# A transformer layer with fp4 feed-forward on one core: row sums from a column of ones, score banks in turn, an earlier root table, and plain fp32 scores for the first batch

## The chip, the core and the metric

The kernel runs on one core of a Trainium2 chip. The metric is the time of the device in microseconds (us), the median of several runs. Beside the runs there is one profiled execution, whose span (first to last instruction) and instruction times are read here.

## The reference, cut to what matters

```python
x = L0_attn_x                                  # (2, 1024, 128) fp32
xn = _layernorm(x, axis=-1)
# attention, causal, one head of 128, two batches
q = relu(xn @ Wq + bq);  k = relu(xn @ Wk + bk);  v = relu(xn @ Wv + bv)
e = einsum('bqd,bkd->bqk', q, k) / sqrt(128) - 10000 * causal
e = exp(e - max(e, axis=-1));  attn = e / sum(e, axis=-1)
attention = relu(einsum('bqk,bkd->bqd', attn, v) @ Wo + bo)
# feed-forward; fp4_linear rounds both operands to fp4 in blocks of 16
h = silu(fp4_linear(xn, w_gate)) * fp4_linear(xn, w_up)     # 352 wide
return x + attention + fp4_linear(h, w_down)
```

## The kernel before, in words

The 2048 rows of x are 16 tiles of 128 rows, in four chunks of four tiles; each batch has eight tiles. Position p in a list `order` says which tile is treated p-th: the first eight positions are batch 0, in order; the other eight are batch 1 (tiles 8, 11, 15, 14, 13, 12, 10, 9).

All work is written by hand as one list of calls for each engine, and semaphores join the lists. A call that must wait holds up all that stands behind it on its engine. TensorE (PE) makes products into PSUM; ScalarE (ACT) copies banks out, takes exponentials, tanh and the step `magic` of the fp4 rounding; VectorE (DVE) takes maxima, Newton steps for 1/sqrt(variance), the rounding sums and products; GpSimd (POOL) scales blocks for the rounding and adds outputs; SyncE (SP) starts most transfers.

The work of a chunk: `layer_norm` of its tiles; `fill_qkv("xnT")` transposes them; `fill_qkv` of qT, kT, vT makes the projections; `vo` multiplies v by Wo. At a position p: `score(p)` makes up to 1024 columns of scores in the two-bank tile `scores`, `row_max(p)` (DVE), `exp(p)` (ACT) with the accumulator giving `row_sum`, `turn_p` transposes the exponentials, `attend(p)` multiplies them with `v_wo` (one product a key tile), and `empty_z(p)` scales that by `row_inv`. `invert_sum(p)` (L866) makes `row_inv` out of `row_sum`. Feed-forward of tile j: `gate_up(j)`, `tanh`, `gate_h`, `up_h`, `max_h`, block scales, `normalise`, `magic`, `add_magic`, `take_magic`, `dequantise`, `turn_h`, `down(j)`.

Three PSUM banks `shared` are handed out in turn after the table `fills`: the n-th fill takes bank n % 3, and waits until fill n - 3 has been copied out. `gate`, `up` and `magic_bank` have one bank each, so `gate_up(j)` waits until `up_h(j - 1)` is done.

A product in fp32 is one call and two PE instructions (one call of `pe.matmul` on fp32). `split_product` (L1008) makes it out of three fp32r products, from a high part and a rest of each operand. Before, `score` does this from position 4 on (`split_scores_from`), and every `gate_up` does. A score of at most 128 columns is a plain product in any case.

At the start PE runs products without use (`keep_busy`, L1050), so that it isn't idle before the first real ones: 17 ahead of `gram`, 12 in `bridge`, 6 behind xnT. `gram` and `sum_bound` make a bound on the scores. If it doesn't hold, all is computed again by a slow path; with these inputs that path isn't taken.

Of the kernel before, what the change touches and what calls it, by code (L numbers as in the profile page):

```python
# [21 lines left out]
ALU = mybir.AluOpType  # L22
# [7 lines left out]
P = 128  # L30
# [9 lines left out]
WARM_UP = 17  # L40
# [8 lines left out]
def layer_kernel(nc, x, wq, bq, wk, bk, wv, bv, wo, bo, w_gate, w_up, w_down, out):  # L49
# [19 lines left out]
    split_scores_from = 4  # L69
# [7 lines left out]
    def halves(p):  # L77
        return -(-keys_of(p) // 4)


    fills = [
# [11 lines left out]
        ("down", 13), ("hT", 15), ("z", 15), ("down", 14), ("down", 15),  # L93
# [10 lines left out]
        ("x", 0), ("w", 0), ("w", 1), ("w", 2), ("x", 1), ("h", 0), ("h", 1), ("h", 2), ("x", 2), ("h", 3),  # L104
        ("x", 3), ("h", 4), ("h", 5), ("h", 6), ("h", 7), ("h", 8), ("h", 9), ("h", 10), ("h", 11), ("h", 12),
# [6 lines left out]
    highs = [("kT", 0), ("qT", 1), ("kT", 1), ("wgT", 0), ("wuT", 0), ("kT", 2), ("qT", 2), ("kT", 3), ("qT", 3)]  # L112
    lows = [("k", 0), ("q", 1), ("k", 1)]
    pool_lows = [("k", 2), ("q", 2), ("k", 3), ("q", 3)]
# [3 lines left out]
    pool_outs = [0, 2, 1, 4, 3, 5, 6, 7, 8, 11, 12, 10, 13, 9]  # L118
    dve_outs = []
    fused_outs = [14, 15]  # L120
    act_outs = [14]
# [3 lines left out]
    out_order = [0, 2, 1, 4, 3, 5, 6, 7, 8, 11, 12, 10, 13, 9, 14, 15]  # L125
# [14 lines left out]
    with ExitStack() as ctx:  # L140
# [51 lines left out]
        v_wo = sb("v_wo", [P, tiles, d])  # L192
# [68 lines left out]
        ones_ready = sem("ones_ready")  # L261
        gram_squared = sem("gram_squared")
# [35 lines left out]
        def normed(engine, c):  # L298
            own = range(c * PER_CHUNK, (c + 1) * PER_CHUNK)
# [68 lines left out]
        def _(sp):  # L368
# [14 lines left out]
            load_bias(bv_col, bv)  # L383
            load_x(2)
# [16 lines left out]
        def _(pool):  # L401
# [102 lines left out]
            pool.memset(ones[:, :], 1.0).then_inc(ones_ready, 1)  # L504
            def square_biases():
# [4 lines left out]
            low_attn("qT"); low_attn("kT"); square_biases(); bound_scores(); low_attn("vT"); normalise(x_quant, 0)  # L510
            normalise(w_quant, 0); normalise(w_quant, 1); normalise(w_quant, 2); dequantise(x_quant, 0)
            normalise(x_quant, 1); dequantise(w_quant, 0); dequantise(w_quant, 1); low_xq(0); dequantise(w_quant, 2)
            dequantise(x_quant, 1); low_xq(1); normalise(h_quant, 0); dequantise(h_quant, 0); normalise(h_quant, 1)
            low_xn(2); normalise(x_quant, 2); normalise(h_quant, 2); dequantise(h_quant, 1); add_out(0)
            normalise(x_quant, 3); normalise(h_quant, 3); dequantise(h_quant, 2); low_xn(3); low_qk("k", 2)
            low_qk("q", 2); dequantise(h_quant, 3); normalise(h_quant, 4); dequantise(x_quant, 2); add_out(2)
            dequantise(x_quant, 3); normalise(h_quant, 5); low_xq(2); dequantise(h_quant, 4); low_qk("k", 3)
            dequantise(h_quant, 5); normalise(h_quant, 6); low_qk("q", 3); normalise(h_quant, 7)
            dequantise(h_quant, 6); low_xq(3); add_out(1); add_out(4); add_out(3); normalise(h_quant, 8)
            dequantise(h_quant, 7); add_out(5); add_out(6); dequantise(h_quant, 8); normalise(h_quant, 9)  # L520
            normalise(h_quant, 10); dequantise(h_quant, 9); add_out(7); add_out(8); dequantise(h_quant, 10)
# [454 lines left out]
        def _(pe):  # L976
# [91 lines left out]
            def score(p):  # L1068
# [13 lines left out]
                if p >= 1:  # L1082
                    after(exp_done, p)
# [135 lines left out]
```

## Time and profile before

| what | value |
|---|---|
| median of 3 runs | 104.17 us (104.17 to 104.53) |
| the profiled execution's own time | 103.79 us |
| its span | 102.0 us |
| PE busy | 95.8 us (94%), 681 instructions |
| PE weight loads busy | 85.2 us (84%) |
| DVE busy | 87.0 us (85%), 293 instructions |
| ACT busy | 79.3 us (78%), 192 instructions |
| POOL busy | 61.8 us (61%), 94 instructions |
| PE's share of the chain that ended last | 78% |

The profiled execution took 0.4 us less than the median of the runs; its own time has 1.8 us outside its span. PE instructions overlap (the next starts while one is still draining), so what an instruction costs PE in a stream is the distance from its start to the start of the next, not its length.

### The profile page before, as it was taken

How to read it: one execution, taken by the hardware profiler on the slowest of the kernel's cores; microseconds unless marked ns; L12 is line 12 of the kernel's file. 1: busy time of each engine (PE TensorE's matmuls, PEld its weight loads, DVE VectorE, ACT ScalarE, POOL GpSimd, SP SyncE). 2: the span in 40 equal slices, each digit the busy share in tenths (PEclk: the TensorE clock that was granted, in tenths of full speed). 3: DMA queues.
4: the chain of work that ended last, by engine and by line, in shares of the span. 5: the costliest groups of instructions: out<-in, count | busy, mean ns of one | idle time of the engine just before them, and what ended most of it. 6: DMA issues, size and time to landing. Idle time of an engine off the chain costs nothing.

```text
span 102.0 us, 2258 instructions
## 1 busy us (share of the span) xinstructions
PE 95.8 (94%) x681; PEld 85.2 (84%) x681; DVE 87.0 (85%) x293; ACT 79.3 (78%) x192; POOL 61.8 (61%) x94
## 2 busy tenths in 40 slices
PE   0999999998999999999999999999999999999980
PEld 0787546867999898999998999899999999999970
DVE  1699979999998998999899798799996997997731
ACT  0569999999788999999994977797765586588830
POOL 6042696856507068389898789889286044494340
PEclk9999999999999999999999999999999999999999
DMA  2993000000000000000001000021001000000023
GB/s 75 308 261 109 3 0 0 10 0 0 0 0 0 0 6 0 0 20 6 0 3 35 3 0 0 0 68 46 21 0 51 0 0 6 0 26 0 6 75 87
DMA packets 6510, 3.12 MB, mean 31 GB/s; under 512 B 929, under 2 KB 6497, under 8 KB 6497
## 3 DMA queue, kind: packets, MB, share of 16 engines
q1 hardware_dynamic: 5168, 2.23, 7.7%
q10 hardware_dynamic: 1328, 0.74, 2.4%
q8 instruction: 6, 0.10, 0.5%
q14 instruction: 8, 0.06, 0.2%
HBM read 1.92 MB, written 1.05 MB: 29 GB/s over the span
## 4 chain that ended last, share of the span: by engine, by line
PE 78%; ACT 14%; issue 2%; POOL 1%; DVE 0%; DVEq 0%; POOLq 0%; ACTq 0%
PE shared L1123 15%; PE shared L1005 15%; PE shared L1138 11%; PE gate L1052 4%; PE scores L1014 4%; PE scores L1016 3%; PE scores L1015 3%; PE gate L1014 3%; PE up L1015 3%; PE gate L1015 3%; PE up L1014 3%; PE up L1016 3%; PE gate L1016 3%; ACT p_sb L628 2%; PE shared L1029 2%
## 5 line engine op out<-in xcount | busy, mean ns | idle before, releaser
L456 POOL TENSOR_TENSOR h_q<-h_round,h_stat 128x352 f32<-128x352 f32 x15 | 12.0, 802 | 13.5 <-DVE h_round L792 13.5
L1123 PE MATMUL shared<-v_wo,p_T 128*128 128x128 f32 x144 | 18.7, 276 | 0.0
L1123 PEld LDWEIGHTS shared<-v_wo,p_T 128*128 128x128 f32 x144 | 17.3, 192 | 0.2 <-ACT p_T L543 0.2
L448 POOL TENSOR_TENSOR h_norm<-h_sb,h_stat 128x352 f32<-128x352 f32 x15 | 11.8, 787 | 4.3 <-DVE h_stat L780 4.0
L628 ACT ACTIVATE p_sb<-scores,neg_max 128x128 f32<-128x128 f32 (+7 forms) x16 | 11.9, 745 | 2.0 <-DVE neg_max L827 2.0
L827 DVE TENSOR_REDUCE neg_max<-scores 128x1 f32<-128x128 f32 (+7 forms) x16 | 12.0, 750 | 1.5 <-PE scores L1093 1.5
L1138 PE MATMUL shared<-w_T,h_T 128*128 128x128 f32 (+1 forms) x96 | 12.9, 276 | 0.0
L1138 PEld LDWEIGHTS shared<-w_T,h_T 128*128 128x128 f32 (+1 forms) x96 | 11.8, 191 | 0.0
L543 ACT ACTIVATE p_T<-shared 128x512 f32<-128x512 f32 (+3 forms) x24 | 11.5, 494 | 0.3
L1005 PE MATMUL shared<-ident,p_sb 128*128 128x128 f32 x72 | 11.2, 274 | 0.2 <-DVE v_wo L847 0.2
L872 DVE SCALAR_TENSOR_TENSOR gated<-tanh_g,gate 128x352 f32<-128x352 f32 x16 | 8.2, 515 | 3.4 <-ACT tanh_g L621 2.9
L1005 PEld LDWEIGHTS shared<-ident,p_sb 128*128 128x128 f32 x72 | 8.3, 141 | 1.6 <-ACT p_sb L628 0.9
L543 ACT ACTIVATE h_T<-shared 128x384 f32<-128x384 f32 x16 | 7.9, 493 | 2.1 <-PE shared L1005 2.0
L621 ACT ACTIVATE tanh_g<-gate 128x352 f32<-128x352 f32 x16 | 7.5, 470 | 2.3 <-PE up L1016 2.3
L543 ACT ACTIVATE z_sb<-shared,row_inv 128x128 f32<-128x128 f32 x16 | 5.8, 372 | 4.1 <-PE shared L1123 3.6
L787 DVE SCALAR_TENSOR_TENSOR h_round<-magic_bank,h_norm 128x352 f32<-128x352 f32 x16 | 8.2, 513 | 0.8 <-ACT magic_bank L551 0.7
L1052 PE MATMUL gate<-ident,ident_bf 128*128 128x256 bf16 x35 | 6.4, 355 | 2.5 <-POOL mask L440 2.5
L551 ACT ACTIVATE magic_bank<-h_norm 128x352 fp32r<-128x352 f32 x16 | 7.7, 479 | 1.1 <-POOL h_norm L448 0.7
L879 DVE TENSOR_TENSOR h_sb<-up,gated 128x352 f32<-128x352 f32 x16 | 8.2, 514 | 0.1
L714 DVE TENSOR_REDUCE h_amax<-h_sb 128x22 f32<-128x352 f32 x16 | 8.1, 507 | 0.0
L462 POOL TENSOR_TENSOR z_sb<-z_sb,x_ffn 128x128 f32<-128x128 f32 x14 | 6.2, 456 | 3.0 <-DVE x_ffn L833 2.0
L792 DVE SCALAR_TENSOR_TENSOR h_round<-magic_bank,h_round 128x352 f32<-128x352 f32 x16 | 7.9, 496 | 0.0
(152 smaller groups left out, 279.2 us busy)
## 6 DMA issues: line engine op xcount, KB each, us to landing
out_dram<-z_sb SPq DMA_DIRECT2D x15, 64.0 KB, 1.6
x_sb<-in_L_attn_x_dram SPq DMA_DIRECT2D x3, 256.0 KB, 3.5
w_raw<-in_L_ffn_w_down_dram ACTq DMA_DIRECT2D x1, 176.0 KB, 3.6
x_sb<-in_L_attn_x_dram SPq DMA_DIRECT2D x1, 128.0 KB, 2.3
x_sb<-in_L_attn_x_dram ACTq DMA_DIRECT2D x1, 128.0 KB, 2.6
w_raw<-in_L_ffn_w_gate_dram ACTq DMA_DIRECT2D x1, 128.0 KB, 3.4
w_raw<-in_L_ffn_w_up_dram ACTq DMA_DIRECT2D x1, 128.0 KB, 3.4
wq_sb<-in_L_attn_Wq_dram SPq DMA_DIRECT2D x1, 64.0 KB, 3.6
```

The costliest lines, as they stand in the source:

```text
L448: pool.tensor_tensor(by_block(q.norm[j]), by_block(q.src[j]), spread(q.stat[j][2], n), ALU.mult).then_inc(q.normed_done, 1)
L456: pool.tensor_tensor(by_block(q.q[j]), by_block(q.rounded[j]), spread(q.stat[j][3], n), ALU.mult).then_inc(q.quantised_done, 1)
L543: act.activation(dst, shared[n % 3][:, src], func, **kw).then_inc(bank_copied, 1)
L628: act.activation(p_sb[:, p % 2, :width], scores[:, :width], ACT.Exp, bias=neg_max[:, p:p + 1], scale=1.0, accum_out=row_sum[:, p:p + 1]).t ...
L827: dve.tensor_reduce(neg_max[:, i:i + 1], scores[:, :keys_of(i) * P], AX.X, ALU.max, negate=True).then_inc(max_done, 1)
L1005: last = pe.transpose(out_bank[:, k * P:(k + 1) * P], src[:, k * P:(k + 1) * P], ident[:, :])
L1014: pe.matmul(dst, a_low, b_high, start=True, stop=False)
L1015: pe.matmul(dst, a_high, b_low, start=False, stop=False)
L1016: return pe.matmul(dst, a_high, b_high, start=False, stop=stop)
L1052: pe.matmul(gate[:, :2 * P], ident_bf[:, :], ident[:, :].bitcast(BF16), start=True, stop=True)
L1123: mm = pe.matmul(z_bank[:, :d], p_T[:, p % 2, k * P:(k + 1) * P], v_wo[:, order[p] // per_batch * per_batch + k, :], start=(k == 0), stop= ...
L1138: mm = pe.matmul(down_bank[:, :d], h_T[:rows, j % 2, k * P:(k + 1) * P], w_T[:rows, 2, k * P:(k + 1) * P], start=(k == 0), stop=(k == k_pa ...
```

## The change

- `exp` gives no sum any more. `v_wo` gets a column of ones at column 128 of each key tile (rows of 132 columns; POOL sets the ones at the start), `attend` multiplies 129 columns in place of 128, and `invert_sum(p)` reads column 128 of the PSUM bank, so it waits for `attend(p)` in place of `exp(p)`.
- `score(p)` of up to 512 columns uses bank p % 2 of `scores` alone, and waits for the exponential of the last position that used a bank of its own.
- The transfers of the last third of w_up and of w_down go from ACT's queue to SP's, behind the biases. ACT's first table load stands behind them before.
- Scores are split from position 8 on in place of 4. The rests of k and q of batch 0 go from DVE to POOL, where they are still made, though no product reads them.
- PE's idle products: 14, 3 and 6 in place of 17, 12 and 6; `sum_bound` stands behind xnT.
- All lists are written in another order, and tile 9's output goes through ACT's queue in place of tile 14's.

```diff
-WARM_UP = 17
+WARM_UP = 14
-    split_scores_from = 4
+    split_scores_from = 8
+    def column_of(p):
+        return CHUNK * (p % 2) if halves(p) == 1 else 0
+    def banks_of(p):
+        return {0, 1} if halves(p) == 2 else {p % 2}
+    def last_before(p):
+        return max([q for q in range(p) if banks_of(q) & banks_of(p)], default=-1)
-    lows = [("k", 0), ("q", 1), ("k", 1)]
-    pool_lows = [("k", 2), ("q", 2), ("k", 3), ("q", 3)]
+    lows = []
+    pool_lows = [("k", 0), ("q", 1), ("k", 1), ("k", 2), ("q", 2), ("q", 3), ("k", 3)]
-        v_wo = sb("v_wo", [P, tiles, d])
+        v_wo = sb("v_wo", [P, tiles, d + 4])
+            sp.dma_start(w_raw[0:last_part, 1, whole:padded], w_up[whole:inner, :]).then_inc(ffn_weights_loaded[1], 16)
+            sp.dma_start(w_raw[:, 2, 0:inner], w_down).then_inc(ffn_weights_loaded[2], 16)
             load_x(2)
+            pool.memset(v_wo[:, :, d:d + 1], 1.0).then_inc(sum_column_ready, 1)
-            act.dma_start(w_raw[:, 2, 0:inner], w_down).then_inc(ffn_weights_loaded[2], 16)
-               scale=1.0, accum_out=row_sum[:, p:p + 1]).then_inc(exp_done, 1)
+               scale=1.0).then_inc(exp_done, 1)
             def invert_sum(p):
-                dve.wait_ge(exp_done, p + 1)
-                dve.reciprocal(row_inv[:, p:p + 1], row_sum[:, p:p + 1]).then_inc(sum_inverted, 1)
+                n = place[("z", p)]
+                dve.wait_ge(bank_filled, n + 1)
+                dve.reciprocal(row_inv[:, p:p + 1], shared[n % 3][:, d:d + 1]).then_inc(sum_inverted, 1)
             def bridge():
-                pe.wait_ge(root_done, 1)
-                keep_busy(5)
-                pe.wait_ge(rstd_steps[0], 3)
-                keep_busy(4)
-                pe.wait_ge(rstd_steps[0], 5)
                 keep_busy(3)
             def score(p):
-                if p >= 1:
-                    after(exp_done, p)
+                if last_before(p) >= 0:
+                    after(exp_done, last_before(p) + 1)
             def attend(p):
-                    mm = pe.matmul(z_bank[:, :d], p_T[:, p % 2, k * P:(k + 1) * P],
-                                   v_wo[:, order[p] // per_batch * per_batch + k, :], start=(k == 0),
+                    mm = pe.matmul(z_bank[:, :d + 1], p_T[:, p % 2, k * P:(k + 1) * P],
+                                   v_wo[:, order[p] // per_batch * per_batch + k, :d + 1], start=(k == 0),
...
-            load_root_table()
-            take_root(0); high_attn("qT"); high_attn("kT"); take_root(1); empty_gram(); load_exp_table()
+            load_root_table()
+            take_root(0); high_attn("qT"); high_attn("kT"); take_root(1); load_exp_table(); empty_gram()
```

On ACT, at the start of the program (`root` is the square root of the variances of tiles 0 to 3), before:

```order
L532 DMA w_raw<-in_L_ffn_w_up_dram 128x2x128
L534 DMA w_raw<-in_L_ffn_w_up_dram 96x128
L535 DMA w_raw<-in_L_ffn_w_down_dram 128x352
L579 ACT_TABLE_LOAD
L579 ACTIVATE no_use<-eps_col 128x1
```

and in the changed kernel:

```order
L549 DMA w_raw<-in_L_ffn_w_up_dram 128x2x128
L600 ACT_TABLE_LOAD
L600 ACTIVATE no_use<-eps_col 128x1
L595 ACTIVATE root<-mean_var,eps_col 128x4
```

Two transfers are gone from ahead of the table load; behind it nothing has moved there.

On PE, from the scores of position 3 (512 columns) to those of position 4 (512 and 128 columns), before:

```order
L1013 MATMUL scores<-k_T,q_T 128x512
L1093 MATMUL scores<-mask,ident_bf 128x128
L1005 MATMUL shared<-ident,p_sb 128x128 x3
L1005 MATMUL shared<-ident,w_q 128x128 x3
L1123 MATMUL shared<-v_wo,p_T 128x128 x2
L1014 MATMUL scores<-k_high,q_low 128x512
L1015 MATMUL scores<-k_low,q_high 128x512
L1016 MATMUL scores<-k_high,q_high 128x512
L1013 MATMUL scores<-k_T,q_T 128x128
```

and in the changed kernel:

```order
L1036 MATMUL scores<-k_T,q_T 128x512
L1123 MATMUL scores<-mask,ident_bf 128x128
L1028 MATMUL shared<-ident,w_q 128x128 x3
L1052 MATMUL shared<-wo_sb,v_T 128x128 x4
L1028 MATMUL shared<-ident,p_sb 128x128 x3
L1154 MATMUL shared<-v_wo,p_T 128x129 x2
L1028 MATMUL shared<-ident,x_norm 128x128 x4
L1036 MATMUL scores<-k_T,q_T 128x512
L1036 MATMUL scores<-k_T,q_T 128x128
```

The same work stands ahead of position 4's scores in both; what has moved there are `vo` of chunk 1 and the transposes of xq (from ahead of position 3's scores to behind them), and one plain product stands where three stood.

On DVE, up to the product of gate and up of tile 1 (`h_sb`), before:

```order
L780 RECIPROCAL h_stat<-h_stat 128x22
L760 SCALAR_TENSOR_TENSOR newton<-newton,var_eps 128x8
L868 RECIPROCAL row_inv<-row_sum 128x1
L872 SCALAR_TENSOR_TENSOR gated<-tanh_g,gate 128x352
L762 SCALAR_TENSOR_TENSOR rstd<-newton,rstd 128x8
L879 TENSOR_TENSOR h_sb<-up,gated 128x352
```

and in the changed kernel:

```order
L802 RECIPROCAL h_stat<-h_stat 128x22
L736 TENSOR_REDUCE x_stat<-xn 128x32
L895 SCALAR_TENSOR_TENSOR gated<-tanh_g,gate 128x352
L891 RECIPROCAL row_inv<-shared 128x1
L793 TENSOR_SCALAR x_stat<-x_stat 128x32
L797 TENSOR_SCALAR x_stat<-x_stat 128x32
L802 RECIPROCAL x_stat<-x_stat 128x32
L902 TENSOR_TENSOR h_sb<-up,gated 128x352
```

`row_inv` (of position 4) now reads a `shared` bank, so this row waits for `attend(4)`, and behind it stand x's block scales and inverse, and then `h_sb` of tile 1.

## Rows read from the trace of the kernel before

**Rows 1.** Windows; us, then PE, weight loads, DVE, ACT, POOL busy (instructions), PEclk, DMA

```profile
9.55:23.82 14.27, 13.45 (x70) 8.45 (x69) 13.65 (x46) 14.27 (x36) 10.62 (x15) 1.00 0.01 2
...
23.82:99.05 75.23, 75.22 (x570) 71.00 (x570) 66.58 (x208) 60.20 (x143) 47.95 (x61) 1.00 0.04 13
```

**Rows 2.** Chain that ended last, whole core: start us, us, what

```profile
22.89 0.80 ACT p_sb L628 x2
...
23.69 0.14 issue
...
97.70 1.35 PE shared L1138 x12
...
99.08 0.30 DVE z_sb L839
```

**Rows 3.** Timeline, head, all engines: start us, us, engine, line, op, operands

```profile
2.31 0.45 ACTq L532 DMA_DIRECT2D w_raw<-in_L_ffn_w_up_dram  x1
...
3.78 1.28 ACT L579 ACT_TABLE_LOAD   x1 [3.78 <-issue]
...
3.88 0.36 DVE L727 BATCH_NORM_AGGREGATE mean_var<-stats 128x2 f32<-128x6 f32 x4
...
6.15 0.23 DVE L727 BATCH_NORM_AGGREGATE mean_var<-stats 128x2 f32<-128x6 f32 x2
...
6.47 0.30 ACT L574 ACTIVATE root<-mean_var,eps_col 128x4 f32<-128x4 f32 x1 [0.43 <-DVE mean_var L727]
...
6.87 0.18 DVE L745 RECIPROCAL rstd<-root 128x4 f32<-128x4 f32 x1
...
7.16 0.28 ACT L649 ACTIVATE squares<-shared 128x128 f32<-128x128 f32 x1 [0.39 <-PE shared L1147]
...
7.49 0.85 DVE L888 TENSOR_SCALAR xn<-x_sb,mean_var,rstd 128x128 f32<-128x128 f32 x3
...
7.81 1.28 ACT L583 ACT_TABLE_LOAD   x1
...
9.55 0.58 ACT L543 ACTIVATE xn_T<-shared 128x512 f32<-128x512 f32 x1
```

**Rows 4.** Timeline, PE alone, the idle products of the head

```profile
2.46 3.81 PE L1052 MATMUL gate<-ident,ident_bf 128*128 128x256 bf16 x17 [2.46 <-POOL mask L440]
...
6.92 1.77 PE L1052 MATMUL gate<-ident,ident_bf 128*128 128x256 bf16 x12
```

**Rows 5.** Timeline, ACT, 14 to 22 us

```profile
14.32 0.37 ACT L628 ACTIVATE p_sb<-scores,neg_max 128x128 f32<-128x128 f32 x1
...
14.66 0.69 ACT L543 ACTIVATE v_T<-shared,bv_col 128x512 f32<-128x512 f32 x1
...
20.75 0.60 ACT L542 ACTIVATE xq_high<-shared 128x512 fp32r<-128x512 f32 x1
...
21.72 0.50 ACT L543 ACTIVATE w_T<-shared 128x384 f32<-128x384 f32 x1
```

**Rows 6.** Timeline, PE, scores of positions 3 (plain) and 5 (split)

```profile
20.88 1.05 PE L1013 MATMUL scores<-k_T,q_T 128*128 128x512 f32 x2
...
21.76 0.22 PE L1093 MATMUL scores<-mask,ident_bf 128*128 128x128 bf16 x1
...
28.54 0.47 PE L1014 MATMUL scores<-k_high,q_low 128*128 128x512 f32 x1
...
28.85 0.39 PE L1015 MATMUL scores<-k_low,q_high 128*128 128x512 f32 x1
...
29.31 0.28 PE L1014 MATMUL scores<-k_high,q_low 128*128 128x256 f32 x1
...
29.67 0.23 PE L1093 MATMUL scores<-mask,ident_bf 128*128 128x128 bf16 x1
```

**Rows 7.** Timeline, POOL, the rest of x's first chunk

```profile
22.37 1.28 POOL L474 TENSOR_TENSOR xq_low<-xq_T,xq_high 128x512 fp32r<-128x512 f32 x1
```

**Rows 8.** Costliest groups: line engine op operands xcount | busy, mean ns

```profile
L879 DVE TENSOR_TENSOR h_sb<-up,gated 128x352 f32<-128x352 f32 x16 | 8.2, 514 | 0.1
```

More of the change, by code:

```diff
@@ L296, in __init__, with normed @@
                 self.quantised_done = sem(f"{kind}_quantised_done")
-        def normed(engine, c):
-            own = range(c * PER_CHUNK, (c + 1) * PER_CHUNK)
+        def normed(engine, c, own=None):
+            own = own or range(c * PER_CHUNK, (c + 1) * PER_CHUNK)
             by_act = [act_norms.index(t) + 1 for t in own if t in act_norms]
@@ L525, in _ @@
+            dequantise(h_quant, 14); add_out(11); add_out(12); add_out(10); add_out(13); add_out(9)
             redo_all(pool, pool_redo)
@@ L543, in empty, with empty_half @@
                 act.activation(dst, shared[n % 3][:, src], func, **kw).then_inc(bank_copied, 1)
+            def empty_half(key):
+                first = 0 if key == "xnTa" else 2 * P
+                empty((key, 0), xn_T[:, 0, first:first + 2 * P], slice(0, 2 * P))
             def magic(q, j):
@@ L627, in exp @@
                     act.wait_ge(bank_filled, max(place[(f"pT{h}", p - 2)] for h in range(halves(p - 2))) + 1)
-                act.activation(p_sb[:, p % 2, :width], scores[:, :width], ACT.Exp, bias=neg_max[:, p:p + 1],
-                               scale=1.0, accum_out=row_sum[:, p:p + 1]).then_inc(exp_done, 1)
+                act.activation(p_sb[:, p % 2, :width], scores[:, column_of(p):column_of(p) + width], ACT.Exp, bias=neg_max[:, p:p + 1],
+                               scale=1.0).then_inc(exp_done, 1)
             def empty_p(p, h):
@@ L826, in row_max @@
                 dve.wait_ge(scores_done, i + 1)
[L827 removed]
+                dve.tensor_reduce(neg_max[:, i:i + 1], scores[:, column_of(i):column_of(i) + keys_of(i) * P], AX.X, ALU.max,
                                   negate=True).then_inc(max_done, 1)
@@ L952, in dve_tile @@
+            take_magic(h_quant, 13); up_h(15); add_magic(h_quant, 14); max_h(15); block_scales(h_quant, 15)
+            block_inverse(h_quant, 15); invert_sum(12); normalise(h_quant, 15); invert_sum(13)
+            take_magic(h_quant, 14); add_ffn(11); add_ffn(12); add_magic(h_quant, 15); take_magic(h_quant, 15)
+            invert_sum(14); dequantise(h_quant, 15); add_ffn(13); invert_sum(15); add_down(14); add_down(15)
+            add_ffn(14); add_ffn(15)
             def dve_tile(batch, t, n):
@@ L1033, in fill_qkv @@
                     after(attn_weights_loaded[kind], 16)
-                    copied(("xnT", c))
+                    halved = ("xnT", c) not in copy_place
+                    copied(("xnTa" if halved else "xnT", c))
                     w = {"qT": wq_sb, "kT": wk_sb, "vT": wv_sb}[kind]
@@ L1041, in fill_qkv @@
                                            xn_T[:, c % 2, :], xn_high[:, c % 2, :], xn_low[:, c % 2, :], True, True)
+                    elif halved:
+                        own_bank = bank((kind, c))
+                        pe.matmul(own_bank[:, :2 * P], w[:, :], xn_T[:, c % 2, :2 * P], start=True, stop=True)
+                        copied(("xnTb", c))
+                        mm = pe.matmul(own_bank[:, 2 * P:], w[:, :], xn_T[:, c % 2, 2 * P:], start=True, stop=True)
                     else:
@@ L1044, in fill_qkv, with fill_half @@
                     mm.then_inc(bank_filled, 1)
+            def fill_half(key):
+                first = 0 if key == "xnTa" else 2
+                normed(pe, 0, range(first, first + 2))
+                transposes((key, 0), xn[:, first * P:(first + 2) * P], 2)
             def fill_xq(c):
@@ L1118, in attend @@
                     copied((f"pT{h}", p))
+                after(sum_column_ready, 1)
                 for c in range(order[p] // per_batch * 2, order[p] // PER_CHUNK + 1):
@@ L1171, in _ @@
-            gate_up(13); turn_h(10); turn_p(11, 0); turn_p(12, 0); score(13); down(10); turn_h(11); turn_p(12, 1)
-            gate_up(14); down(11); attend(11); gate_up(15); turn_h(12); turn_p(13, 0); score(14); turn_p(13, 1)
-            attend(12); turn_h(13); attend(13); turn_p(14, 0); score(15); down(12); turn_h(14); attend(14)
-            turn_p(15, 0); down(13); turn_h(15); attend(15); down(14); down(15)
+            gram(); bridge(); fill_qkv("xnT", 0); keep_busy(6); sum_bound(); fill_qkv("qT", 0); fill_qkv("kT", 0)
@@ new lines, in _ @@
+            fill_xq(1); attend(5); gate_up(2); fill_qkv("vT", 2); fill_qkv("xnT", 3); fill_qkv("qT", 2)
+            fill_qkv("vo", 2); gate_up(3); fill_qkv("kT", 2); score(7); fill_qkv("qT", 3); turn_p(6, 0)
+            fill_qkv("vT", 3); gate_up(4); turn_h(0); turn_p(6, 1); fill_qkv("kT", 3); down(0); fill_xq(2); score(8)
+            score(9); gate_up(5); attend(6); turn_p(7, 1); turn_p(7, 0); gate_up(6); turn_h(1); turn_h(2)
+            fill_qkv("vo", 3); turn_p(8, 0); down(1); gate_up(7); score(10); down(2); attend(7); turn_h(3)
@@ new lines, in _ @@
+            gate_up(8); score(11); turn_h(4); turn_p(9, 0); down(3); gate_up(9); turn_h(5); turn_h(6); down(4)
+            down(5); score(12); attend(8); turn_p(10, 1); gate_up(10); turn_h(7); turn_p(10, 0); attend(9)
+            fill_xq(3); score(13); turn_p(11, 1); gate_up(11); turn_p(11, 0); turn_p(12, 1); attend(10); gate_up(12)
+            turn_h(8); score(14); down(6); turn_p(12, 0); score(15); gate_up(13); down(7); down(8); turn_h(9)
+            turn_h(10); gate_up(14); down(9); turn_h(11); attend(11); gate_up(15); turn_p(13, 1); down(10)
@@ L1176, in pe_tile @@
+            turn_h(12); turn_p(13, 0); turn_p(14, 0); attend(12); attend(13); down(11); down(12); turn_h(13)
+            turn_p(15, 0); attend(14); down(13); turn_h(14); turn_h(15); attend(15); down(14); down(15)
             def pe_tile(batch, t, n):
```

219 lines of the change are left out of this document (104 added, 115 removed), and 23 rows, old and new, of the table fills.

## The prediction

> **What bounds the kernel now.** Read the windows first. From 23.82 to 99.05 us PE is busy 75.22 of 75.23 us, with DVE at 66.58 and ACT at 60.20 [rows 1]: in this stretch PE never waits, and only PE's own work counts. In the stretch ahead of it, 9.55 to 23.82, it is ACT that is busy all the time (14.27 of 14.27 us), while PE has 13.45 and overlapping at that [rows 1]. The chain of waits says the same: ACT's exponential of position 3 ends at 23.69, and 0.14 us later PE starts the scores of position 4 [rows 2]. At the end PE's last twelve passes of `down` run from 97.70, DVE adds at 99.08, and the output leaves [rows 2]. So the time is a sum of three: a head that ends with the scores of position 4 (23.82), PE's work behind it (75.23), a tail (102.0 - 99.05 = 2.95). The order of the lists shows that the same work stands ahead of position 4's scores in both kernels, so the three can be compared term by term.
>
> **The head: the root table.** ACT's table load starts at 3.78, behind six transfers; the fourth is issued at 2.31 and takes 0.45 [rows 3]. With the last two gone the load starts at about 2.8 and ends at 4.1. The variances of tiles 0 to 3 are made from 3.88 to 4.24 [rows 3], so the first root can start at about 4.3 in place of 5.06 at the earliest. Not all of this arrives: the second root starts at 6.47, after the variances issued at 6.15, and DVE goes on at 6.87 [rows 3]. The new DVE list keeps the second root's step ahead of `layer_norm(0)`, so the norms wait for it. I put the variances 0.15 us earlier (two small steps are now ahead of the x that DVE waits for), the root at 6.3 and the DVE step at 6.75. Four norms at 0.28 each (three in 0.85 [rows 3]) end at 7.9, before at about 8.3. On ACT the exponential's table now follows the second root: 6.6 plus 1.28 and 0.1 for the empty activation is 8.0; then the two squares of `gram`, 7.16 to 7.81 = 0.65 [rows 3], and the bias, 0.1. The copy of xn_T starts at 8.75 in place of 9.55 [rows 3]: -0.8. PE's four transposes are through by 8.6, so ACT is what counts. From both sides: -1.1 if `gram`'s squares fit into a gap ahead of the table, -0.3 if a weight lands late behind the moved transfers.
>
> A table load is where a rule speaks against this. The trunk of the argument is the row: the load takes 1.28 us and the next activation follows at once, in the first load (3.78 to 5.06) and in the second (7.81) [rows 3]. The Trainium skill (ScalarE: Activation LUTs, What ACT_TABLE_LOAD costs) adds a drain of about 1.38 us to each switch. By that rule xn_T would be copied at about 10.1 and the head would end later than before; the trace does not show the drain, and the measurement decides.
>
> **The head: ACT's list.** Between the copy of xn_T and the end of the exponential of position 3 ACT works 14.14 us (9.55 to 23.69). The new list leaves xq's two copies until later, 20.75 to 21.72 = 0.97 [rows 5], and takes in a copy of 384 columns (0.50 [rows 5]) and the bound's copy (0.1). Four accumulator reads go; the first exponential holds ACT for 14.66 - 14.32 = 0.34 [rows 5], and I take 0.1 off each: -0.4 (bounds 0 to -0.8). That is 14.14 - 0.97 + 0.6 - 0.4 = 13.4, so exponential 3 ends at 22.15 and the scores of position 4 could start at 22.3. DVE is close behind: its list from the norms to maximum 3 is 13.5 us of rows of the kinds it has before (it loses two rests of k and q there), from 7.9 to 21.4, and exponential 3 takes up to 0.80 with its read [rows 2], 22.1. Two engines this close catch each other, so I take 22.4: -1.4. Bounds: 21.9 (PE's own 12.5 us of products behind a start at 9.1, plus its waits) and 23.4 (each wait on DVE missed by a little).
>
> **POOL.** It gets three rests of 128x512, 1.28 us each by the nearest row [rows 7], so +3.8 us, and w's and x's `dequantise` stand behind them; PE's transposes of w_up and x wait for those. POOL has 14.27 - 10.62 = 3.65 us free in the head [rows 1]. I cost this at nothing, since the weight blocks now go first on POOL and DVE; with the cover gone it is 1.28 us on the head, which the upper bound of 23.4 nearly covers.
>
> **PE's work behind position 4.** Plain in place of split, 512 columns: from 20.88 to 21.76 = 0.88 against, split, 0.31 for the first product and 0.23 for each of the next two (28.85 to 29.31 is two) = 0.77 when it follows another type, 0.69 when it follows a split one [rows 6]. 256 columns: half of 0.88 = 0.44 against 0.36 (29.31 to 29.67) [rows 6]. 384, between the two: 0.66 against 0.53. Positions 4 to 7 have four first halves (4 x 0.11), and 0, 256, 384 and 512 columns more than 128-wide plain ones (0 + 0.08 + 0.13 + 0.19): +0.84. The 0.08 of a change to fp32r is also saved in three places where the new list puts two split groups together (gate_up(2) and vT, gate_up(3) and kT, vT and gate_up(4)): -0.24. The 129th column: 138 passes behind position 4 with one column more. A pass of 128 columns is 1.35 / 12 = 0.112 [rows 2]; for one column in 128, 0.1 us in all. Bounds: 0 if the weight load sets the pace, and if an odd width were rounded up to 256 columns, +15 us, for which nothing speaks, as split products cost 0.12, 0.23 for 256, 512 columns. Sum +0.7.
>
> **Waits.** Before there are none to take away here, so new ones can only add. The sixteen reciprocals now read PSUM and wait for `attend`. A reciprocal takes 0.18 [rows 3] and the DVE add out of PSUM 0.30 [rows 2]: 0 to 0.1 each, on an engine with 75.23 - 66.58 = 8.6 us free [rows 1]. What stands behind them is dearer, see the rivals. Banks of scores in turn matter for positions 1 to 3, inside the head, and little behind it. I take 0.1 of new PE waits, bounds 0 to 1.5.
>
> **Tail.** Tile 9 needs z, reciprocal, copy, add and transfer while PE does its last 1.35 us [rows 2]; tile 15's path is the same as before. Nothing, at most +0.3.
>
> **Sum.** -1.4 + 0.7 + 0.1 = -0.6 us. Against the profiled execution: 103.8 becomes 103.2. The runs shown have a median 0.4 above it, 104.17, so the forecast is 103.6. A measurement of this kernel can tell about 0.5% (0.52 us) from no change, so the forecast lies just beyond that line.
>
> **Rivals.**
> - *The head keeps most of its time.* DVE, not ACT, ends it: exponential 3 at 23.1, position 4 at 23.2, so -0.6 + 0.7 + 0.1 = +0.2, 104.4. For it: DVE 13.65 of 14.27 us busy there [rows 1]. Against: ACT's list is shorter by 0.7 and had no gap.
> - *The reciprocal blocks DVE (slower).* In the new list `up_h(1)` stands behind the reciprocal of position 4. Between gate_up(1) and gate_up(2) PE has 22 passes and 8 transposes, 3.3 us; `attend(4)` ends after 1.6 of them. Then come a hop of about 0.3 each way, the reciprocal 0.18 to 0.3, x's two scales and inverse (about 0.5) and `up_h` 0.51 [rows 8]: 1.6 to 1.9 of the 1.7 left. It decides from the point where this chain is longer than what PE has in between. If it misses by 0.25 at this place and seven alike, +2.0: 104.17 - 0.6 - 0.1 + 2.0 = 105.4. Against: the list seems to leave a little at each place I followed (tiles 1 to 4).
> - *The clock rises later (slower).* Idle products cost 3.81 / 17 = 0.22 at first and 12 take 1.77 later, so PE goes from 1.2 to 2.4 GHz among those, at about 7.5 us, after nearly five busy microseconds [rows 4]. The granted clock in the windows' PEclk column reads 1.00 all the same [rows 1]. In the changed kernel PE stops at about 5.5 until wk is there, and from 7.3 until the norms at 7.9. If the rise comes behind the projections of q and k, these cost 0.88 more each, +1.5 to 2: 105.3.
> - *Weight loads are the true bound (much faster).* They are busy 71.00 of 75.23 us [rows 1]. The Trainium skill (Trainium Kernel Development and Optimization, Performance Expectations) calls weight-load busy the good metric and matmul busy a bad one. Taken as the bound, seven plain scores save one load each, and columns are free: at about 0.19 us a load, -1.3 and not +0.84, so about 101.4. The prices of [rows 6] contradict it: plain is dearer with fewer loads.
>
> **Chances.** Forecast 0.52 (own range 103.0 to 104.1), head kept 0.25, reciprocal 0.14, clock 0.07, weight loads 0.02. Faster by over 0.5%: 0.40 of the first (where the sum is -0.55 or better) plus 0.02 and 0.02 of a head better than 21.9: 0.44. Slower by over 0.5%: 0.14 + 0.07, plus 0.02 of the second: 0.23. Same: the rest, 0.33. The range 102.8 to 105.0 leaves out the low end of the last rival and most of the two slow ones.
>
> **What would show it.** The first table load at 2.8; xn_T copied at 8.75; position 4's scores at 22.4, plain, 0.88 for 512 columns; PE's last pass ending at about 98.45; PE busy without gaps between; passes of `attend` at 0.112 to 0.113. It is wrong if position 4 starts after 23, or if PE waits on `h_sb` behind a reciprocal in sum for over 0.5 us, or if idle products at 7.5 to 9 us still take 0.21.

## The result, and the profile after

Over 22 runs the changed kernel takes 104.45 us at the median (104.15 to 105.87), the kernel before, run on the same chip, 104.13 (103.94 to 104.53, 22 runs). The ratio of the means is 1.0055, 95% interval 1.0036 to 1.0073: slower by 0.55%. The forecast was 103.6 and faster. Of the 22 runs 14 lie at 104.15 to 104.49 and 8 at 105.61 to 105.87, while the kernel before has none of the second kind; the ratio takes in five of the eight long runs, and the 14 short ones alone (median 104.42) are 0.3% above the kernel before. None of the long ones was profiled; a long run of a variant (e5, below) points to PE's clock.

The profiled execution took 104.31 us with a span of 102.5 (before: 103.79 and 102.0). Of its page, the span and the busy times:

```profile
span 102.5 us, 2201 instructions
...
PE 96.2 (94%) x662; PEld 82.9 (81%) x662; DVE 88.0 (86%) x290; ACT 79.0 (77%) x176; POOL 64.7 (63%) x98
```

The windows that answer to [rows 1]: from the copy of xn_T to position 4's scores, and from there to the start of PE's last pass.

```profile
8.87:22.95 14.08, 13.84 (x74) 8.96 (x73) 13.21 (x47) 13.70 (x32) 11.59 (x16) 1.00 0.06 19
22.95:99.93 76.98, 76.64 (x564) 70.04 (x563) 68.57 (x209) 60.58 (x133) 49.97 (x64) 1.00 0.04 13
```

Three sums stand side by side. The head ends at 22.95 in place of 23.82: -0.87. From position 4's scores to the start of PE's last pass it is 76.98 in place of 74.95 (98.77 - 23.82): +2.03. From there to the end of the span it is 2.58 in place of 3.23: -0.65. Together +0.5, the difference of the spans. In the head it is now PE, with 13.84 of 14.08, that is busiest, not ACT with 13.70; behind it PE has 0.34 us without work, before 0.01.

The head's timeline, to be read against [rows 3]:

```profile
2.79 1.28 ACT L600 ACT_TABLE_LOAD   x1 [2.79 <-issue]
...
4.08 0.20 ACT L600 ACTIVATE no_use<-eps_col 128x1 f32<-128x1 f32 x1
...
4.43 0.30 ACT L595 ACTIVATE root<-mean_var,eps_col 128x4 f32<-128x4 f32 x1
...
6.31 0.30 ACT L595 ACTIVATE root<-mean_var,eps_col 128x4 f32<-128x4 f32 x1 [0.30 <-DVE mean_var L749]
...
6.63 1.28 ACT L604 ACT_TABLE_LOAD   x1
...
7.01 1.11 DVE L911 TENSOR_SCALAR xn<-x_sb,mean_var,rstd 128x128 f32<-128x128 f32 x4
...
8.87 0.60 ACT L560 ACTIVATE xn_T<-shared 128x512 f32<-128x512 f32 x1
```

The table load starts where it was forecast (2.79), the copy of xn_T 0.12 late (8.87 for 8.75). The end of the head: ACT's exponential of position 3, and what PE does then.

```profile
21.86 0.71 ACT L649 ACTIVATE p_sb<-scores,neg_max 128x512 f32<-128x512 f32 x1
...
22.49 0.63 PE L1028 MATMUL shared<-ident,x_norm 128*128 128x128 f32 x4
22.95 1.25 PE L1036 MATMUL scores<-k_T,q_T 128*128 128x512 f32 x4
```

The chain of waits behind it, at the two places where PE waits longest:

```profile
25.18 0.78 ACT p_sb L649
25.96 0.04 issue
26.00 1.13 PE scores L1036 x2
...
96.83 0.06 DVE row_inv L891
96.90 0.40 issue
97.29 0.54 DVE h_q L829
97.83 0.04 issue
97.87 0.55 PE shared L1028 x3
```

First the exponential of position 4, for which PE waits 0.42 us ahead of position 5's scores; then h_q of tile 15, queued on DVE behind a reciprocal, for which the transposes wait 0.24 us.

### The profile page after: what moved, and what is told of

Read it like the earlier page. It is cut to its first block, busy times and chain, and to the rows that moved or that the text cites. A ratio compares the mean times of both kernels' runs of the same rounds, so it can differ in the third digit from the quotient of the medians.

```text
span 102.5 us, 2201 instructions
## 1 busy us (share of the span) xinstructions
PE 96.2 (94%) x662; PEld 82.9 (81%) x662; DVE 88.0 (86%) x290; ACT 79.0 (77%) x176; POOL 64.7 (63%) x98
## 3 DMA queue, kind: packets, MB, share of 16 engines
HBM read 1.92 MB, written 1.05 MB: 29 GB/s over the span
## 4 chain that ended last, share of the span: by engine, by line
PE 85%; DVE 5%; ACT 3%; DMA 2%; issue 1%; DVEq 0%; ACTq 0%
PE shared L1028 16%; PE shared L1154 16%; PE shared L1169 10%; PE scores L1036 7%; PE shared L1072 5%; PE shared L1052 4%; PE gate L1037 3%; PE gate L1038 3%; PE up L1039 3%; PE up L1038 3%; PE up L1037 2%; PE gate L1039 2%; DMA x_sb<-in_L_attn_x_dram 2%; PE scores L1037 2%; PE scores L1038 2%; PE scores L1039 2%
## 5 line engine op out<-in xcount | busy, mean ns | idle before, releaser
L1154 PE MATMUL shared<-v_wo,p_T 128*128 128x129 f32 x144 | 18.9, 278 | 0.1
L1036 PE MATMUL scores<-k_T,q_T 128*128 128x512 f32 (+3 forms) x28 | 10.0, 463 | 0.3 <-ACT p_sb L649 0.3
L1036 PEld LDWEIGHTS scores<-k_T,q_T 128*128 128x128 f32 x28 | 4.8, 190 | 3.7 <-issue 2.6
```

What stands on the lines that cost most here:

```text
L1036: return pe.matmul(dst, a, b, start=True, stop=stop)
L1154: mm = pe.matmul(z_bank[:, :d + 1], p_T[:, p % 2, k * P:(k + 1) * P], v_wo[:, order[p] // per_batch * per_batch + k, :d + 1], start=(k == ...
```

## The experiments

In every job the kernel before ran beside them: 104.03 in the first (e1 to e4), 104.13 in the second (e5, e6, e9, e10), 104.02 in the third (e13, e7, e8, e14). The first four ask for the price of the parts.

**e1: the kernel before with plain scores for the first batch.**

```diff
-    split_scores_from = 4
+    split_scores_from = 8
```

> The kernel before with the scores of positions 4 to 7 as plain fp32 products and nothing else. Theory: in a stream the first product of a split group starts only 0.31 us before the second, but the pass ahead of the group is given 0.03 in place of 0.11, so a split group of 512 columns costs 0.70 and not 0.77, whatever stands ahead; plain costs 0.88. Then four first halves cost 0.19 each, the rest 0.08 + 0.13 + 0.19: +1.15 us. Rival, my price on record: 0.11 for a first half, +0.84 us. Third: the wait of score 5 for exponential 4 grows too, +1.3 or more. The trace tells the first two apart by the sum over PE's starts behind position 4.

104.96 us (104.78 to 105.31), ratio 1.0097 (1.0080 to 1.0114): +0.93. PE's passes behind position 4 add up to 75.99 in place of 74.95: +1.04, of which 0.80 in the score products and 0.25 in the transposes ahead of them. What these are is seen on PE's timeline at position 5. Before:

```profile
28.18 0.60 PE L1005 MATMUL shared<-ident,x_norm 128*128 128x128 f32 x4
```

and e1:

```profile
28.50 0.60 PE L1005 MATMUL shared<-ident,x_norm 128*128 128x128 f32 x4
28.93 1.46 PE L1013 MATMUL scores<-k_T,q_T 128*128 128x512 f32 x4
```

Before, the four transposes seem to take 0.36 us, as the split product behind them starts at 28.54 [rows 6]; in e1 they take 0.43. The start of a split product is recorded 0.08 early, only 0.03 behind the pass ahead of it, and its own distance to the next is then 0.08 too long. From the transposes' start to the end of the first half it is 28.18 to 29.31 = 1.13 before, and 28.50 to 29.79 (0.43 and two passes of 0.43) = 1.29 here: 0.16 for each first half, not the 0.11 of the forecast. Four of those and the 0.40 of the second halves make 1.04, and 1.04 was measured.

**e2: the changed kernel with split scores again** (`split_scores_from = 4`).

> The changed kernel with the scores split from position 4 on again. By 0.19 for a first half: -1.15 us of PE work; the rest of k's second chunk is ready on POOL at 23.25 and the scores of position 4 start at 22.95, so about 0.3 to 0.4 is lost there and up to 0.3 more where score 5 waits for exponential 4: -0.5 to -0.9 against the changed kernel. By my price on record (0.84, and 0.24 given back in the order): -0.0 to -0.5.

103.75 us (103.62 to 105.11), against 104.45: -0.7, ratio to before 0.9993 (0.9967 to 1.0019). Told from the kernel before in each job it is -0.6 (104.45 stands 0.32 above 104.13, 103.75 stands 0.28 below 104.03). So plain scores cost 0.6 to 0.9 us in both kernels. Without them the changed kernel's median is 0.3 lower than before, but the interval, with one run at 105.11 in it, does not tell that from no difference.

**e3: the changed kernel with the idle products of before, e4: the kernel before with those of the changed one.** The core of e3; e4 is its reverse:

```diff
-WARM_UP = 14
+WARM_UP = 17
             def bridge():
+                pe.wait_ge(root_done, 1)
+                keep_busy(5)
+                pe.wait_ge(rstd_steps[0], 3)
+                keep_busy(4)
+                pe.wait_ge(rstd_steps[0], 5)
                 keep_busy(3)
```

> The changed kernel with the 17 idle products and the 12 of the bridge, with its waits, as before. Theory: about a third of the changed kernel's runs take 1.3 us more because PE pauses at 5.4 and 7.2 us and its clock then rises later; with PE kept busy no run is that long, and the median stays at 104.4 or within 0.2 of it. Rival: the long runs have another cause (a transfer, ACT's queue): then a third of these runs is long too.

> The kernel before with 14 and 3 idle products in place of 17 and 12, and no waits between them. PE then pauses from about 7.2 to 8.4. Theory of the clock: some of the runs are 1 to 1.5 us longer than the others, the rest equal to before. Rival: all runs equal to before.

e3: 104.65 us (104.24 to 105.17), and no run at 105.6. e4: 104.99 at the median of 12 runs (103.9 to 107.14), five of them at 105.3 to 106.2 and one at 107.14, where the kernel before stays under 104.6 (over all jobs it has one run of 78 above 105). So fewer idle products bring long runs in the kernel before: 6 of 12 against 1 of 78. That more of them take the long runs away is not shown: e3 has none in 6, where the changed kernel has 8 in 22, but e2 with the same three idle products has only one in 10. Nor can their price be told, as e3's runs spread over 0.9 us; its profile is of the longest, with a wait of 0.56 us that stands below at e7.

**e5: the changed kernel with the accumulator's row sums.** `accum_out=row_sum` again, the reciprocal behind the exponential, `attend` 128 columns wide.

> The changed kernel with its row sums taken again by the exponential's accumulator (sixteen reads of 0.19 to 0.20 us each on ACT), the reciprocal from row_sum as soon as the exponential is done, and attend's products 128 columns wide. Three prices are disputed. My theory: the column of ones costs PE about 0.1 us in all (138 passes of 0.112), the reciprocal behind attend costs 0.24 us at one place (the transposes of h_q of tile 15), and the accumulator's read would make PE wait 0.2 longer at position 5's scores: together within 0.2 of the changed kernel (104.25 to 104.65; 104.45 was its median), attend's passes still 0.111 to 0.112. Rival A, the on-record one that the reciprocal holds DVE up at many places: 0.5 us or more faster than the changed kernel, under 104.0. Rival B, the column costs much more than 1 part in 128: PE's passes behind position 4 shorter by over 0.5 us.

105.69 us: four runs at 105.66 to 105.91 and two at 104.56 and 104.57. The two stand some 0.15 above the changed kernel's own of that kind; `attend`'s mean distance between passes is 0.1126 in place of 0.1121. The column, the reciprocals and the reads come out nearly even: rival A (0.5 faster) and rival B are both out. In the profile the wait of 0.24 ahead of tile 15's transposes is gone, and that ahead of position 5's scores is 0.54 in place of 0.42, both as expected. The profile is of a long run and shows what makes one. PE's timeline of e5:

```profile
6.74 0.85 PE L1085 MATMUL gate<-ident,ident_bf 128*128 128x256 bf16 x3
8.29 1.12 PE L1027 MATMUL shared<-ident,xn 128*128 128x128 f32 x4 [0.71 <-DVE xn L910]
9.20 1.49 PE L1085 MATMUL gate<-ident,ident_bf 128*128 128x256 bf16 x6
...
10.77 1.45 PE L1071 MATMUL shared<-xn_T,wq_sb 128*128 128x512 f32 x2
12.06 1.02 PE L1071 MATMUL shared<-xn_T,wk_sb 128*128 128x512 f32 x2
```

and of the changed kernel, in a short one:

```profile
6.77 0.60 PE L1086 MATMUL gate<-ident,ident_bf 128*128 128x256 bf16 x3
8.18 0.66 PE L1028 MATMUL shared<-ident,xn 128*128 128x128 f32 x4 [0.81 <-DVE xn L911]
8.67 0.82 PE L1086 MATMUL gate<-ident,ident_bf 128*128 128x256 bf16 x6
...
9.52 0.70 PE L1072 MATMUL shared<-xn_T,wq_sb 128*128 128x512 f32 x1
```

The same instructions: four transposes 1.12 against 0.66, six idle products 1.49 against 0.82. In e5 PE still runs at the lower level of 1.2 GHz there (256 columns in 0.21 us) and rises to 2.4 in the product of q. The projection of q starts 1.25 us later, and position 4's scores 1.3 (24.25).

**The tail.** It had come out 0.65 shorter, which nothing in the forecast explained. e6 takes the nearest reason, the queues of the last outputs, and e9 the other edit that touches queues.

**e6: the kernel before with tile 9's output on ACT's queue and tile 14's on SP's** (`act_outs = [9]`, and the two exchanged in `out_order`).

> The kernel before with one edit at its end: the output of tile 9 is issued by ACT's queue and that of tile 14 by SP's, as in the changed kernel. In the traces the time from the last output's issue to SP's wake-up is 2.21 to 2.29 us with the placement of before and 1.55 to 1.56 with the changed one. Theory: the placement does it, so the run is 0.5 to 0.7 us shorter than before (103.4 to 103.6; before 104.1) with the last landing 1.6 us behind its issue. Rival: the landing time differs for another reason (what the output waits behind), and the time is that of before within 0.15.

104.03 us (103.81 to 104.66), ratio 0.9986 (0.9959 to 1.0013); the span is the 102.0 of before. The theory falls.

**e9: the kernel before with the two weight loads on SP's queue.**

```diff
-                act.dma_start(w_raw[0:last_part, n, whole:padded], w[whole:inner, :])...
-            act.dma_start(w_raw[:, 2, 0:inner], w_down)...
+                if n == 0:
+                    act.dma_start(w_raw[0:last_part, n, whole:padded], w[whole:inner, :])...
+            sp.dma_start(w_raw[0:last_part, 1, whole:padded], w_up[whole:inner, :])...
+            sp.dma_start(w_raw[:, 2, 0:inner], w_down)...
```

> The kernel before with the last rows of w_up and w_down loaded from SP's queue, so that ACT's root table is loaded two issues earlier, at 2.8 in place of 3.78 us; nothing else moved. Theory: the first root comes 0.7 us earlier, but xn_T's copy stands behind gram's squares and the exponential's table, which wait for the second root (6.47) and it for the last variances: the copy moves by 0 to 0.2 and the time is that of before within 0.2 (103.9 to 104.3). Rival: the table's place is what the head's gain comes from: the copy at 9.0 or earlier and 0.5 us or more off, under 103.6.

103.24 us (102.65 to 103.38), ratio 0.9886 (0.9850 to 0.9922): this is the fastest of all kernels here. Yet both theory and rival missed, since nothing of it is in the head. Of its timeline:

```profile
7.78 1.28 ACT L586 ACT_TABLE_LOAD   x1
...
9.53 0.59 ACT L546 ACTIVATE xn_T<-shared 128x512 f32<-128x512 f32 x1
...
23.99 0.47 PE L1017 MATMUL scores<-k_high,q_low 128*128 128x512 f32 x1 [0.36 <-ACT p_sb L631]
```

xn_T is copied at 9.53 (before 9.55) and position 4 starts at 23.99, even 0.17 later. The span is 101.5 all the same: the tail is 0.65 shorter. (The spans differ by 0.5, the medians by 0.9. Of the difference 0.34 is the profiled execution of the kernel before, 103.79, which is shorter than its median; and the rest is within e9's own runs, two of which are at 102.65 and 102.67, without a profile.) The DMA view shows the reason. First the kernel before, 100.2 to 101.2, in 40 slices of 25 ns; these are the packets of the last output:

```profile
DMA  0144798998663210000000000000000000000090
GB/s 0 61 143 143 225 287 266 573 307 246 185 185 82 62 21 0 0 0 0 0 0 0 0 0 0 0 0 0 0 0 20 20 20 20 20 20 20 20 656 0
...
q1 hardware_dynamic: 144, 0.07, 22.1%
...
q14 instruction: 1, 0.01, 3.7%
```

and e9, 100.4 to 101.3:

```profile
GB/s 0 114 159 205 273 319 250 341 319 206 228 205 137 91 46 23 0 0 0 0 0 0 0 0 0 0 0 0 0 0 0 0 0 0 0 0 0 0 0 0
...
q1 hardware_dynamic: 144, 0.07, 24.6%
```

Both move 144 packets. In the kernel before an instruction fetch of 8 KB (q14) falls among them, from 100.38 to 100.97. Of the output 135 packets are there by 100.60, and the last nine (the 20 GB/s late in the row, the pace of one engine) only from 100.97 to 101.16, behind the fetch. In e9 the fetch comes at 101.37, behind the output. In e6 it stands where it was, at 100.40.

**e10: e9, and the changed kernel's order at the start** (the exponential's table straight behind the second root on ACT, xn_T ahead of the bound there, xn's transposes ahead of the bound's product on PE).

> The kernel before with the two weight loads on SP's queue, and in addition the order of the changed kernel at the very start: on ACT the exponential's table straight behind the second root and the copy of xn_T ahead of the bound's; on PE the transposes of xn ahead of the bound's product. Scores, sums, banks and everything from the projections on are as before. Theory: xn_T is copied at 8.9 to 9.1 in place of 9.55, and as ACT was busy without a gap from there to position 4's scores, about 0.5 of it arrives: scores of position 4 at 23.2 to 23.4 in place of 23.82, 103.5 to 103.7. Rival: something between, DVE or the banks, takes it back, position 4 stays at 23.7 to 23.9 and the time is that of before within 0.15: then the head's 0.87 of the changed kernel came from its new lists and banks, not from the start.

103.4 us (103.28 to 103.67), ratio 0.9922 (0.9893 to 0.9952), but xn_T is copied at 9.48, since its transposes start at 8.84, and position 4 starts at 24.33. The expected 0.5 is not there: the gain is again the tail's (from DVE's last sum out of PSUM to the end of the span 2.3, before 2.9). The start is not the changed kernel's, though. e10 keeps the twelve idle products of before, and PE goes from them to the transposes without a pause:

```profile
6.92 2.08 PE L1055 MATMUL gate<-ident,ident_bf 128*128 128x256 bf16 x12
...
8.84 0.60 PE L1008 MATMUL shared<-ident,xn 128*128 128x128 f32 x4
```

The norms are through at 8.43 (7.58 and 0.85), and with three idle products the changed kernel starts these transposes at 8.18. So whether the 0.87 of the changed kernel's head comes from its start or from the rest of its lists stays open.

**e13: the kernel before with three one-element activations more on ACT.**

```diff
-            magic(h_quant, 7); empty_z(8); empty_h(6); empty_p(9, 0); exp(10); ...
+            magic(h_quant, 7); empty_z(8); idle_act(0); empty_h(6); idle_act(1); empty_p(9, 0); exp(10); ...
```

(and `idle_act(2)` behind `tanh(11)`)

> The kernel before with three one-element activations more on ACT, at 70 to 77 us, where ACT isn't the bound; every queue's transfers stay. The question is the tail. In the trace of before an instruction fetch of 8 KB takes 0.59 us from 100.38 on, in the middle of the last output's packets (100.24 on): nine of its 144 packets move only from 100.97 to 101.16, and SP wakes 2.21 us after its issue. With the two weight loads taken from ACT's queue the fetch started at 101.37, after the output, and SP woke 1.55 us after the issue. Theory: the fetch is ACT's, and its time depends on how many instructions ACT has run; three more put it about 1 us earlier, off the last output: 103.4 to 103.6 in place of 104.1, with SP's wake-up 1.6 us behind the last issue. Rival: the fetch isn't ACT's, or falls on the output wherever ACT stands: 104.1 as before, or up to 0.2 more for the three activations.

103.40 us (103.37 to 103.53), ratio 0.9938 (0.9919 to 0.9957): with three instructions more the kernel is 0.6 us faster. The DMA view, 98.7 to 99.6:

```profile
GB/s 0 0 0 0 0 432 137 182 228 250 296 205 296 296 228 205 137 114 69 23 0 0 0 0 0 0 0 0 23 23 23 23 23 23 23 23 0 0 0 0
...
q14 instruction: 1, 0.01, 3.6%
```

The fetch now stands at 98.82, on an earlier output, whose late packets nobody waits for. The last output has all its packets by 100.79, and the span is 101.5. The fetch goes with the count of ACT's instructions, and the theory holds. All fourteen profiles agree. From the start of PE's last pass to the end of the span it is 3.22 to 3.29 us in the four whose fetch falls among the packets of the last output (before, e1, e4, e6), and 2.57 to 2.67 in the ten others, e5 with its accumulator reads among them.

**e7: the changed kernel with gate_up(0) ahead of position 5's scores** (and on DVE w_up's rest earlier, and position 5's maximum behind five small steps of rstd).

```diff
-            score(4); attend(2); turn_p(3, 0); fill_weights("wdT", 2); score(5); turn_p(4, 0); gate_up(0)
+            score(4); attend(2); turn_p(3, 0); fill_weights("wdT", 2); gate_up(0); score(5); turn_p(4, 0)
```

> The changed kernel with gate_up(0) ahead of the scores of position 5 on PE, and to allow it w_up's rest made 1 us earlier on DVE (ahead of x's rounding), and the maximum of position 5 five small DVE steps later. It takes away what PE waited for: 0.42 us at position 5's scores, for the exponential of position 4. Theory: the waits there are a real cost of the new order, PE waits 0.4 less and the time is 104.0 to 104.15 (the changed kernel 104.45). Rival: DVE, which is late behind it, gives the wait back at gate_up(1) or (2): 104.4 to 104.9.

105.89 us (105.80 to 106.01): +1.4, beyond the rival too. Of the waits (us in total, times, longest):

```profile
PE scores L1036 <- ACT p_sb L649: 1.2, 1, 1.2
PE gate L1037 <- DVE w_low L885: 0.4, 1, 0.4
```

PE waits 0.57 for w_up's rest at the moved product, and 1.4 at position 6's scores for the exponential of position 5: 0.57 + 1.4 - 0.42 is 1.55, and the span is 1.6 longer (104.1). Only a part of the 1.4 comes from the later scores. In e7:

```profile
27.80 1.06 POOL L471 TENSOR_TENSOR x_norm<-x_norm,x_stat 128x512 f32<-128x512 f32 x1 [1.19 <-DVE x_norm L814]
...
27.82 1.05 DVE L782 SCALAR_TENSOR_TENSOR newton<-newton,var_eps 128x8 f32<-128x8 f32 x1
...
29.40 0.95 DVE L849 TENSOR_REDUCE neg_max<-scores 128x1 f32<-128x768 f32 x1
```

and in the changed kernel:

```profile
27.65 0.96 DVE L849 TENSOR_REDUCE neg_max<-scores 128x1 f32<-128x768 f32 x1 [0.24 <-PE scores L1123]
```

A step of rstd that takes 0.17 elsewhere starts 0.02 us behind an instruction of POOL and ends with it, 1.05 later, and the maximum stands behind it: it starts 0.74 after the scores are there (28.44 and 0.22). The same happens in e14 (DVE 28.76 for 1.05, POOL 28.73 for 1.06). In e3 it is a step of x's block scales (DVE 35.17 for 1.29, POOL 35.15 for 1.27), and PE waits 0.56 us for the `h_sb` behind it. Without it PE would wait some 0.7 at position 6's scores, and e7 would still be about 0.8 longer than the changed kernel; this is an estimate from these rows (0.57 + 0.66 - 0.42), not a run.

**e8: the changed kernel with split scores and eleven idle products in place of three, e14: the same with e7's order.**

> The changed kernel with the scores split from position 4 again (103.75 alone) and eleven idle products in place of three ahead of the transposes of xn, without waits between, so that PE isn't idle from 7.2 to 8.2 us. Theory of the clock: a part of the changed kernel's runs is 1.3 us longer (7 of 22, and 4 of 6 with the accumulator) because PE's clock falls or rises late around this gap; with the gap filled none of the runs is over 104.6 and the median is 103.6 to 103.8. Rival: the long runs have another cause (DMA, code loading), and some of these runs are at 105.0 or more all the same.

> The changed kernel with all three: split scores from position 4, eleven idle products, and gate_up(0) ahead of position 5's scores. If the prices of the single steps add: 104.45 - 0.7 - 0.4 = 103.35, none over 104.3; a rival, that with split scores DVE and POOL are late at that place (the rest of k waits for POOL already), gives 103.7 to 104.0.

e8: 103.80 us (103.66 to 104.10, 12 runs), none of them long. As e2, with three idle products, had only one of ten at 105.11, this tells little of the idle products, and the gap was not filled: PE still stood idle for 0.62 us ahead of the transposes. e14: 105.70 (105.55 to 106.24), for e7's reason: PE's longest wait is 1.7 us, at position 6's scores. Its profile, of the longest run, has the lower clock at a place without a gap:

```profile
6.90 2.15 PE L1086 MATMUL gate<-ident,ident_bf 128*128 128x256 bf16 x11
8.88 0.60 PE L1028 MATMUL shared<-ident,xn 128*128 128x128 f32 x4
```

These products are 0.21 us apart up to 8.4 and 0.11 from 8.55 on. What decides in which execution the clock rises at 7, in which at 8.5 (e14) and in which at 11 (e5) stays open.

## Why the prediction was wrong, point by point

- **Head, -1.4 forecast, -0.87 measured.** The steps up to xn_T held (8.87 for 8.75). The step that failed is "ACT's list" as the head's bound. The list took 13.7 us for 13.4, so exponential 3 ended at 22.57 for 22.15, and position 4's scores began only at 22.95, as PE itself was not through. PE's start was put at 9.1, from which its floor of 21.9 followed; q's product starts at 9.52, since 8.75 plus the 0.64 from the start of the copy to that product (9.55 to 10.19 before) is already 9.4. From there PE has 12.7 us of work and 0.7 of waits.
- **Plain scores, +0.84 forecast, 1.04 in e1.** The term was mis-sized by the record: a first half costs 0.16 more and not 0.11, as the pass ahead of a split product is recorded too short.
- **Credit for fewer changes to fp32r, -0.24 forecast, nothing.** The 0.08 that was to be saved is that same artefact of the record. Sum of this and the last point: +0.60 forecast, +1.04 measured.
- **Waits, +0.1 forecast, 0.66 measured.** 0.42 at position 5's scores, a place the forecast did not look at, and 0.24 at the transposes of tile 15. ACT's two copies of xq, which the forecast took out of the head at -0.97, now stand at 23.16 and 23.65, ahead of the exponential of position 4 (25.15) that PE waits for. The last three points explain 1.7 of the 2.03; the 129th column has room for the forecast 0.1, and some 0.2 stays open as to its cause. Its place can be told: four of PE's passes are 0.10 longer than their kind (those at 26.00, 48.89, 91.42 and 95.86), and before two are (31.10 and 59.20).
- **POOL, put at nothing:** this held. x's first chunk is ready on POOL at 22.02 (20.96 and 1.06), and PE takes it at 22.49.
- **Tail, 0 forecast, -0.65 measured.** Missed. In the kernel before an instruction fetch falls on the last output; two transfers fewer or three instructions more on ACT move it away (e9, e13). In the changed kernel, whose list for ACT is another one, the last fetches start at 97.96 and 102.30, off the output (packets up to 101.76); which of its edits does that is not separated.
- **The reciprocal as the slower side's rival:** it was to block DVE at `h_sb`. No such wait is in the changed kernel, and the 0.56 us in e3 come with a stretched step of DVE (see e7). What the reciprocal does hold up is `h_q` of tile 15, 0.24 us, which is gone in e5. e5 says the sums are nearly even in price.
- **The clock as rival (0.07):** e5's profile has it, at the place named and of about the size named (+1.3 against the +1.5 to 2). In the changed kernel 8 of 22 runs are longer by as much, which makes it likely there, though none of them was profiled. It hardly moves the median (104.42 for the short runs alone), but it does move the ratio of the means.
- **Weight loads as the true bound:** out. In e1, from 23.80 to 99.90, they are busy 69.96 us in place of 71.00 [rows 1] and the kernel is 0.93 slower. What failed is to take their time as what the stretch must cost. The Trainium skill (Trainium Kernel Development and Optimization, Performance Expectations) names weight-load busy, as a share, among the good metrics for how close a kernel is to its roofline. That agrees here: the share went from 94% to 92% (69.96 of 76.10) while the kernel became slower.
- **The table load:** 2.79 plus 1.28 is 4.07, and the next activation starts at 4.08; at the switch to the exponential's table 6.63 plus 1.28 is 7.91, and the next starts at 7.92. The drain that the Trainium skill (ScalarE: Activation LUTs, What ACT_TABLE_LOAD costs) adds to a switch is not in this trace either.

In sum the forecast of -0.6 missed by 1.1 us on the profiled execution: head 0.5, PE's work 0.7 (0.44 scores, 0.2 open), waits 0.55, against the tail's -0.65. The kernel before would have gained more from one edit of the change than from all: with the two loads moved alone it takes 103.24.

## What to carry to other kernels

Price a change of instruction type by the stretch from a common start ahead of it to a common end behind it, never by one row's distance, as the record can shift a start from one row into the next. Look in the DMA view for instruction fetches beside the last output: a few instructions more or fewer on an engine can take 0.6 us off the end, and such a gain comes and goes with any edit, so an edit's own worth is told only after this is taken out. Where two engines are nearly equal in a stretch, work the second out from its real start as carefully as the first. Work that is moved out of a stretch lands ahead of something else: follow it there.

## What the runs showed of the hardware

- An instruction fetch of 8 KB takes 0.31 to 0.82 us on one DMA engine, and the packets of an output on that engine wait behind it: the last nine of 144 landed at 101.16 in place of about 100.6, and the tail was 0.6 to 0.7 longer than in the kernels without it.
- The start of a split (fp32r) product of 512 columns is recorded 0.03 us behind a pass of 128 columns, and 0.31 ahead of the next; behind another split product it is 0.23. Both together are as long as 0.11 and 0.23.
- The clock's rise differs between executions of one program. In e5's profiled run it came in q's product at about 11 us, in the changed kernel's at 7, with the same instructions of PE ahead of it.
- A small DVE instruction that started 0.02 to 0.03 us behind one of POOL's ended with it: 1.05 us (e7, e14) and 1.29 us (e3) in place of 0.17. Why it happens at these places and not at others is not shown.
- The first pass of fp32 scores that PE had waited for takes 0.10 us more to the next: 26.00 to 26.54 in the changed kernel and 31.34 to 31.87 in e7, in place of 0.43.
